# The Gram products of a recommendation tower: four samples in one product of 108 columns, or two column tiles with two samples each

### What is the reference?

```python
e = jnp.stack([tbl_f[ids[:, f]] for f in range(26)], axis=1)      # 2048 x 26 x 128, 26 tables
combined = jnp.concatenate([r_dense_features[:, None, :], e], axis=1)          # 27 vectors a sample
interactions = jnp.einsum('bnd,bmd->bnm', combined, combined)                  # one 27x27 Gram a sample
z = jnp.concatenate([r_dense_features, interactions[:, triu_i, triu_j]], axis=1)
h = jnp.concatenate([z, r_dense_features], axis=1)
h = jnp.maximum(h @ W_top1 + b_top1, 0.0)                                      # 607 -> 512
h = jnp.maximum(h @ W_top2 + b_top2, 0.0)                                      # 512 -> 256
y = h @ W_top3                                                                 # 256 -> 1
```

### What does the change do?

A product now holds two samples: 54 columns of weights and 54 moving columns. The samples 0 and 1 of each four go to the array's columns from 0 on and PSUM partitions 0 to 53, samples 2 and 3 to the column tile at 64 and partitions 64 to 117. A unit's eight groups now take 432 fp32 elements of one PSUM bank per partition, where they took 432 in each of two. The copies to `gout` cover partitions 0 to 117 and 432 elements in each; the ten partitions between the tiles are written once with zeros at the start, together with 22 that the products overwrite. The stores read each sample's block from its new partitions.

```diff
+    HALVES = 2
+    ROWS = P // 2 + HALVES * N
...
         def unit_move(u):
 
-            return (gout[0:LANES * N, :, :, u * UG:(u + 1) * UG].rearrange("p j m (k g) -> p k (j m) g", k=2),
-                    ps_g[0:LANES * N, u % 2, :, 0:4 * LANES * N].rearrange("p k (g q) -> p k q g", g=4))
+
+            return (gout[0:ROWS, 0:HALVES, :, u * UG:(u + 1) * UG].rearrange("p j m g -> p (j m) g"),
+                    ps_g[0:ROWS, u % 2, 0, 0:UG * HALVES * N].rearrange("p (g q) -> p q g", g=UG))
...
         def store_lane(eng, b, j):
+            p0 = P // 2 * (j // HALVES) + N * (j % HALVES)
             eng.dma_start(scr[b].rearrange("(n m j g) -> j n m g", n=N, m=N, j=LANES)[j],
-                          gout[N * j:N * (j + 1), j]).then_inc(s_scr, 16)
+                          gout[p0:p0 + N, j % HALVES]).then_inc(s_scr, 16)
...
+            nc.vector.memset(ps_g[P // 4:P // 2, :, 0, :], 0.0).then_inc(s_blank, 1)
...
             pe.wait_ge(s_ident16, 1)
+            pe.wait_ge(s_blank, 1)
...
                     for g in range(UG):
                         g0 = u * UG + g
-                        lanes = featT[:, b, LANES * g0:LANES * (g0 + 1), :]
-                        last = nc.tensor.matmul(ps_g[0:LANES * N, u % 2, g // 4,
-                                                     (g % 4) * LANES * N:(g % 4 + 1) * LANES * N],
-                                                lanes, lanes, start=True, stop=True)
+                        for j in (0, HALVES):
+                            lanes = featT[:, b, LANES * g0 + j:LANES * g0 + j + HALVES, :]
+                            p0 = P // 2 * (j // HALVES)
+                            last = nc.tensor.matmul(ps_g[p0:p0 + HALVES * N, u % 2, 0,
+                                                         g * HALVES * N:(g + 1) * HALVES * N],
+                                                    lanes, lanes, start=True, stop=True, tile_position=(0, p0))
                     last.then_inc(s_gram, 1)
```

More of the change, by code:

```diff
@@ L168, in dlrm_tower_kernel @@
         s_w1_h, s_w1_l = sem("s_w1_h"), sem("s_w1_l")
+        s_blank = sem("s_blank")
         s_tab_h, s_tab_l = ([sem(f"{n}{x}") for x in range(NL)] for n in ("s_tab_h", "s_tab_l"))
```

### Where does the old version spend its time?

How to read it: one execution, slowest core, us unless ns; L and a number is a source line. 1 busy time by engine, 2 the same in 40 slices (tenths; PEclk the granted TensorE clock), 3 DMA queues, 4 the chain that set the end, 5 groups by cost and what they waited for, 6 DMA issues and landing times.

```text
span 412.5 us, 8545 instructions
## 1 busy us (share of the span) xinstructions
PE 376.6 (91%) x3220; PEld 362.4 (88%) x3220; DVE 212.9 (52%) x217; ACT 197.1 (48%) x292; POOL 284.8 (69%) x296
## 2 busy tenths in 40 slices
PE   1978888889999999998999999999999899997997
PEld 1977878789989998898989998899989898997996
DVE  4758494647546656465355565565464555340200
ACT  3254464446463654535544745455455545454132
POOL 6778777777777777777777777777777777772000
PEclk9999999999999999999999999999999999999899
DMA  7956142524243434333242424243242424241030
GB/s 207 253 154 178 47 105 56 110 60 106 60 93 78 87 79 87 77 80 80 53 105 59 100 69 87 76 87 82 63 95 62 100 59 89 68 89 44 0 56 1
DMA packets 70852, 35.48 MB, mean 86 GB/s; under 512 B 56549, under 2 KB 64853, under 8 KB 70834
## 3 DMA queue, kind: packets, MB, share of 16 engines
q1 hardware_dynamic: 60142, 16.15, 18.6%
q0 software_dynamic: 9216, 18.89, 18.0%
q10 hardware_dynamic: 1476, 0.19, 0.4%
HBM read 29.22 MB, written 5.98 MB: 85 GB/s over the span
## 4 chain that ended last, share of the span: by engine, by line
POOL 62%; issue 21%; PE 14%; ACT 1%; DMA 1%; POOLq 0%
POOL emb L397 62%; PE ps_g L735 3%; PE ps_t L703 3%; PE ps_m L762 1%; PE ps_t L762 1%; PE ps_m L774 1%; PE ps_g L839 1%; PE ps_m L783 1%; PE ps_t L839 1%; DMA emb<-in_tbl_dram,idx 1%; PE ps_t L723 1%; PE ps_g L774 0%; ACT featT L527 0%; DMA idx<-in_ids_dram 0%; PE ps_g L850 0%
## 5 line engine op out<-in xcount | busy, mean ns | idle before, releaser
L397 POOL DMA_INDIRECT emb<-in_tbl_dram,idx x288 | 283.9, 986 | 89.2 <-issue 87.5
L430 DVE TENSOR_TENSOR onehot<-ps_id,row 125x1024 fp32r<-125x1024 f32 (+3 forms) x136 | 153.3, 1185 | 70.9 <-PE ps_id L686 62.2
L703 PE MATMUL ps_t<-onehot,tab_h 125*128 125x256 f32 (+1 forms) x562 | 147.2, 299 | 7.0 <-DVE tab_l L441 5.9
L703 PE MATMUL ps_t<-onehot,tab_l 125*128 125x256 f32 (+1 forms) x562 | 141.8, 290 | 0.0
L703 PEld LDWEIGHTS ps_t<-onehot,tab_h 125*128 125x128 f32 x562 | 111.8, 199 | 8.3 <-issue 6.5
L703 PEld LDWEIGHTS ps_t<-onehot,tab_l 125*128 125x128 f32 x562 | 112.0, 199 | 0.0
L735 PEld LDWEIGHTS ps_g<-featT 128*108 128x108 f32 x1024 | 100.3, 178 | 11.5 <-ACT featT L527 9.3
L735 PE MATMUL ps_g<-featT 128*108 128x108 f32 x1024 | 102.3, 262 | 8.2 <-ACT featT L527 8.0
L527 ACT COPY featT<-ps_t 128x512 f32<-128x512 f32 (+1 forms) x96 | 91.3, 1018 | 13.6 <-PE ps_t L723 13.2
L535 ACT COPY featT<-ps_t 128x256 f32<-128x256 f32 x64 | 38.3, 710 | 97.9 <-PE ps_t L703 97.9
L448 DVE COPY gout<-ps_g 108x864 f32<-108x864 f32 x32 | 33.8, 1058 | 70.4 <-PE ps_g L735 70.4
(11 more groups left out here) (64 smaller groups left out, 169.4 us busy)
## 6 DMA issues: line engine op xcount, KB each, us to landing
gram_dram<-gout SPq DMA_DIRECT2D x62, 91.1 KB
emb<-in_tbl_dram,idx POOLq DMA_INDIRECT x288, 2.7
z_raw<-gram_dram SPq DMA_DIRECT2D x32, 58.5 KB
gout<-in_tbl_dram SPq DMA_DIRECT2D x3, 448.0 KB
emb<-in_r_dense_features_dram SPq DMA_DIRECT2D x16, 64.0 KB, 2.0
featT<-in_tbl_dram SPq DMA_DIRECT2D x2, 448.0 KB
early<-in_tbl_dram SPq DMA_DIRECT2D x2, 448.0 KB
z_raw<-gram_dram SPq DMA_DIRECT2D x16, 52.0 KB
```

Source lines behind the costliest of these rows:

```text
L397: pool.indirect_dma_start(emb[:, b, k, x, :], None, tables[n - 1][:, :], bass.IndirectOffsetOnAxis(ap=idx[:, b, n - 1:n], axis=0),).then_i ...
L430: nc.vector.tensor_tensor(onehot[:, buffer(x, e), 0:c, 0:w].bitcast(fp32r), numbers, mine, ALU.is_equal).then_inc(s_onehot, 1)
L703: last = nc.tensor.matmul(out, part[:, FIRST[x] + e * c + k, :].bitcast(fp32r), onehot[:, buffer(x, e), k, 0:width(x, i)].bitcast(fp32r), ...
```

### How long did it take before?

| | before |
|---|---|
| median of 3 runs (lowest to highest) | 416.92 us (414.87 to 417.7) |
| the profiled execution: its time, its span | 414.36 us, 412.5 us |
| TensorE matmul busy | 376.6 us (91%), 3220 instructions |
| TensorE weight load busy | 362.4 us (88%) |
| VectorE / ScalarE / GpSimd busy | 212.9 (52%) / 197.1 (48%) / 284.8 us (69%) |
| mean granted TensorE clock | 0.996 |
| chain that ended last, by engine | GpSimd 62%, issue 21%, TensorE 14%, ScalarE 1%, DMA 1% |
| copies of a Gram unit to `gout`, 108 partitions x 864 | VectorE 32 x 1058 ns, ScalarE 32 x 878 ns |
| weight loads of the Gram products | 1024 x 178 ns |

### What was expected?

GpSimd's gathers were taken to bound the steady pairs, TensorE the end. Savings of 2.8, 3.7 and about 0.4 us, less about 1 us, made 5.9 us, giving 411 us, range 407.5 to 423.

### Did it help?

New time over old: 0.9723, so faster.

| | before | after |
|---|---|---|
| median (lowest to highest), 4 runs each | 415.89 us (412.55 to 417.7) | 403.75 us (403.12 to 405.45) |
| ratio, 95% interval | | 0.9723, 0.965 to 0.9797 |
| profiled execution: time, span | 414.36, 412.5 us | 405.45, 403.6 us |
| TensorE matmul busy | 376.6 us, x3220 | 347.0 us, x4244 |
| VectorE / ScalarE busy | 212.9 / 197.1 us | 200.3 / 187.6 us |

The account below looks back on a forecast made before the run.

Parts of the forecast that it names:

- The end: After the gather at 347 us, nearly all TensorE: both last Gram blocks shorten; 6.9 us, less about 1 us, gives 5.9 us.
- the front: Steady pairs ahead of the last pair: GpSimd's gathers set the pace, so TensorE's saving there was given no gain.
- In the steady pairs the gain is then slack behind the gathers: Steady pairs: 288 gathers of mean 986 ns set the pace, so TensorE's shorter blocks save no time there.
- The overlap: Gram blocks: loads and matmuls of the array's two halves run side by side, about 3.5 us a tile; taken as likelier.
- The turn-taking case: Gram blocks: the two halves take turns, 128 x 55 ns = 7.0 us a tile, 0.7 us more; no separate chance given.
- The 12 ns that I added per matmul: Gram matmuls: fixed part of the pitch, beside about 0.8 ns a column, giving some 55 ns for 54 columns.
- The sum for 424 us: Whole kernel if halves take turns: seven pairs add about 0.8 us each, the end 1.4 us.
- the 0.7 us of idle time that can be used: Steady pair, turn-taking: TensorE idles 1.3 us, of which some 0.6 us are waits that stay.
- 2.8 + 3.7 + 0.4 - 1 = 5.9 us: Kernel's end: savings of the two last Gram blocks and the last eviction, less layout changes and eviction waits.
- The saving in the last copy: Last eviction, 878 ns on ScalarE, moves half as many elements per partition: about 0.4 us saved.
- the 1 us taken off for changes of layout and waits on evictions: Kernel's end: about 1 us deducted from the 6.9 us for changes between two layouts and waits on evictions.

### Why was the prediction wrong in its size?

The direction was right: 411 us was forecast, 403.75 us measured. The gain was twice the forecast 5.9 us (411 against the 416.92 us known then).

**The main cause, outright.** The end gave about what was forecast; the front, set at nothing, gave the rest. The end: a tile's Gram block shrank from 6.3 to 3.6 us, and both of the last pair count in full; with the former length nearly given back in the last pair alone (blocks of 5.8 and 7.4 us) the kernel took 410.2 us, 6.4 us more. The front: in the profiled executions the last pair's first block starts 3.4 us earlier, since the gather ahead of it landed 5.0 us earlier (344.6 against 349.6 us), less 1.6 us that TensorE lost behind it at a granted clock of 0.79. The gathers came earlier because VectorE's subtractions held them for less: the 288 gathers were busy for 278.8 us instead of 283.9. Why they met fewer subtractions is not shown.

**Where the step failed.** "In the steady pairs the gain is then slack behind the gathers": that step gave the front of the kernel nothing, and the front was worth 3.4 us in the profiled executions and 5.7 us by the medians (12.1 - 6.4). It took the gathers' mean of 986 ns for a fixed pace of GpSimd. But 11.9 of their 283.9 us were holds by VectorE: with one operand of its subtractions in PSUM they took 272.0 us. VectorE's work follows TensorE's, so a faster TensorE moves it against the gathers; after the change the mean was 968 ns. The forecast was right that TensorE's own time becomes slack: its waits for gathers grew from 3.8 to 27.1 us.

**TensorE's own pace.** It was all but equal to the gathers' before the change: 44.6 to 44.9 us a pair where nothing was waited for, against 44.95 us for 36 undisturbed gathers. That is why slowing it a little too much costs time. With blocks of 5.8 us ahead of the last pair it still waited for gathers, and the kernel took 404.6 us, 0.9 us more than with short ones. With blocks of 6.4 us it never waited and took 409.0, 5.3 us more; but these are 0.1 to 0.2 us longer than the former ones, enough to lift its period to 45.2 us. With everything given back in this way, the copies too, the kernel took 416.4 us, as before the change, but with TensorE on the chain for 89% and not GpSimd. An estimate for the former pace alone: the last pair's first block started at 356.3 us in before, 3.8 us of waits for gathers ahead of it, so TensorE by itself would have been there at 352.6 us, no later than the 352.9 us after the change. In that execution the front's gain came through the gathers; blocks of exactly the former length were not run.

**The overlap.** It was taken as likelier than not and it is there: 3.57 us a block where 3.5 was forecast. The same products ordered so that eight neighbours share a column tile take 5.49 us a block and 407.9 us in all. The Trainium skill, TensorEngine Tiling (Array Packing), Key Properties, says that different tiles can load weights and multiply in parallel; these blocks agree with it. The turn-taking case was priced at 7.0 us a block, too high: its pitch is 43 ns, not 55. The 12 ns that I added per matmul, from a line through two pitches, isn't there. The sum for 424 us was also a little off: 1.4 us less the 0.7 us of idle time that can be used leaves 0.7 us a pair, not 0.8, for about 423 us.

**The end.** 2.8 + 3.7 + 0.4 - 1 = 5.9 us was forecast. The blocks gave 2.7 and 3.2 us, and the time from the first of them to the end shrank by 5.5 us in the profiled executions. The saving in the last copy is not visible on the path, as TensorE goes on with layers of other tiles while the last copy and the stores run: from the last block's end it took 22.8 us, before 22.6. No run shows the 1 us taken off for changes of layout and waits on evictions as a term of its own. A loss of 1.6 us is there, but ahead of the blocks: the granted clock of 0.79 behind a wait that the change itself lengthened, which shows in the 8.3 us from the last chained gather's landing to the block, against 6.7.

**The gathers.** They ended 5.2 us earlier in the profiled execution of after than in that of before, and were held for 5.1 us less. What holds them was shown: with one operand of VectorE's subtractions moved to PSUM, every gather but the first takes 0.94 us, they end at 362.9 us, and the kernel takes 398.1 us. The Trainium skill, SBUF — State Buffer, the section SBUF: two separate sides, says that a VectorE operation with two SBUF inputs and a GpSimd operation that reads SBUF exclude each other; the trace agrees (1.67 us for a gather that starts inside such a subtraction). In before, seven long gathers overlap the subtraction for the dense part and make up 3.5 us of the difference; in after there is none. Why the profiled execution before had 11.9 us of held gathers and the others with these subtractions in SBUF between 5.6 and 8.1 us (their gathers' busy time less 272.0) is open: neither blocks of 5.8 us, nor of 6.4 us, nor the long copies brought them back, each kernel was profiled once, and where the subtractions fall differs from kernel to kernel.

### What carries over to other kernels?

The mean time of an operation on the engine that the chain names need not be that engine's own pace. Look for long ones among them and for what runs beside these, before writing off a saving elsewhere as slack: here 19 of 288 gathers took over 1.2 us beside VectorE's two-input operations, and a change on TensorE took 5.1 us off the gathers' time. Add up, too, how long the faster engine really waits for the slower: 3.8 us in a span of 412 means that they are almost equal, and that a small loss on either costs time.

To find out what a shortened stretch is worth, give its length back in one part of the kernel at a time with repeated, harmless work, and compare the padded stretch and the period with those of the kernel before: here 5.8 us a block said "nothing" and 6.4 us said "5.3 us", and the former 6.3 us lies between. An equal total is no proof; the chain must be the same too. Small products in two column tiles should alternate between the tiles.

### What did the runs show of the hardware?

- Two column tiles with alternating products overlap almost fully: a further recorded matmul of 54 fp32 columns cost 23 ns (96 of them 2.2 us), against a pitch of 43 ns when neighbours share a tile. A block of 128 carries about 0.6 us over 128 x 23 ns; how much of it is a drain between layouts and how much a wait for a copy was not separated.
- A gather issued by GpSimd is held by VectorE's work on two SBUF inputs, up to 2.44 us for one gather in these traces, and not with one input in PSUM. In this kernel that is worth 5.7 us of 403.75. Starting inside the VectorE operation isn't the whole condition: in before, a gather at 67.10 us took 1.80 us although the subtraction began 0.36 us behind it.
- A TensorE that waited more was granted less: mean clock 0.969 with 27.1 us of waits for gathers after the change, 0.996 with 3.8 us before it. Behind a wait of 2.67 us in after, matmuls took 0.41 us; those of the same shape 3 us later took 0.28:

```profile
231.83 0.90 PE L731 MATMUL ps_t<-ident,emb 128*128 128x128 f32 x4 [2.67 <-DMA emb<-in_tbl_dram,idx]
...
232.74 0.41 PE L711 MATMUL ps_t<-onehot,tab_l 125*128 125x256 f32 x1
...
235.69 0.28 PE L711 MATMUL ps_t<-onehot,tab_l 125*128 125x256 f32 x1
```
